# Cross-attention and feed-forward on eight cores: Q products of 512 columns, V product rounds as own steps, feed-forward weights in four loads, new orders

## The chip, the cores and the metric
The kernel runs on the 8 cores of one Trainium2 chip. Each core takes 2 of the 16 batches (2 x 128 tokens) and works alone; no data passes between cores. The metric is device time in microseconds (us) of the slowest core. The five engines of a core are TensorE (PE in the rows; PEld is its weight load), VectorE (DVE), ScalarE (ACT), GpSimd (POOL) and SyncE (SP, which issues most DMAs).

## The reference
For x and a context of 16 x 128 x 1024 floats:

```python
def attention(xn, ctx):                      # 32 query heads, 8 key/value heads of 32
    Q, K, V = xn @ Wq + bq, ctx @ Wk + bk, ctx @ Wv + bv
    w = softmax(Q K^T / sqrt(32))            # per head, 128 x 128 per batch
    return (w V) @ Wo + bo
x = x + attention(layernorm(x), ctx)
x = x + scale * (ei(layernorm(x)) @ kernel)  # ei: last 20% of the columns times -4
```

Wq, Wo and kernel are 1024 x 1024, Wk and Wv 1024 x 256.

## The kernel before, in words
**Number form.** The products of K, V, Q and the output projection are made from 32-bit values that are each split in a high part (rounded by ScalarE, `split_hi`) and a low part (the difference, by VectorE or GpSimd, `split_lo`). A product is then three: high x high, high x low, low x high (`TERMS`). Scores and the sums over V are plain 32-bit products, each of which is two products in the trace (x32 in it for the 16 of one scores step, x64 for the 32 of one round of V sums). The feed-forward uses 16-bit halves of x and 16-bit weights.

**Stages on TensorE.** `kv_chunk(k)` multiplies K and V for one eighth of the 1024 inputs; `transpose_x(b)` turns the normalised x of batch b. `q_steps(j, g, k0, k1)` makes Q for half j (0 or 1) and group g (0 to 3) over inputs k0 to k1: at each k three products of 256 columns (both batches side by side) into one bank. `scores(grp)`, grp 0 to 3 over (j, b), writes four banks; then, for each of the 16 units n (4 to a group), VectorE finds the row maxima (`row_max`), ScalarE the exponentials and their sums (`exps`, 4 ACTIVATE each), VectorE the reciprocals (`recip`), GpSimd multiplies (`normalise`), VectorE turns the result (`turn_p`). `attend(grp)` sums over V in two rounds r of 32 small products and `y_out` splits the sums. `project(b, h, k0, k1)` is the output projection (3 products of 512 columns at each k), `transpose_x2` and `ffn` the rest. ScalarE's `q_out(j, g)` takes Q from its bank, adds the bias, writes it to `q_s`, and frees the bank.

**What sets the order.** Everything is written out by hand: each engine walks a table of steps (`PE_STEPS`, `ACT_STEPS`, `DVE_STEPS`, `POOL_STEPS`, `SP_STEPS`) in order, and waits with semaphores on the others. No scheduler moves anything. A late step holds up all that stands behind it on its engine. The weights come through six buffers of 4 KB a partition (`raw`), so SyncE's `load_raw(i)` waits until the chunk that had the buffer six loads earlier is split. Chunks 17 to 24 are Wo. `turn_v` issues six DMAs that turn V over the partitions; `attend(0)` waits for them. GpSimd issues the load of the feed-forward weights.

Of the kernel before, what the change touches and what calls it, by code (L numbers as in the profile page):

```python
# [3 lines left out]
F32 = mybir.dt.float32  # L4
# [42 lines left out]
def raw_order():  # L47
# [15 lines left out]
N_UNIT = len(UNITS)  # L63


FFN_COLS = (((0, HALF), (HALF, D)), ((0, HALF), (HALF, D - P), (D - P, D)))
FFN_FIRST = (0, len(FFN_COLS[0]))
N_WARM = 48
# [23 lines left out]
    ("split_hi", 0), ("split_hi", 1), ("split_hi", 2), ("split_hi", 3), ("xt_out", 0), ("split_hi", 4),  # L92
    ("split_hi", 5), ("split_hi", 6), ("split_hi", 7), ("split_hi", 9), ("split_hi", 8), ("xt_out", 1),
    ("k_out", 0), ("split_hi", 10), ("split_hi", 11), ("k_out", 1), ("split_hi", 12), ("split_hi", 13),
    ("split_hi", 14), ("q_out", 0, 0), ("split_hi", 15), ("q_out", 0, 1), ("q_out", 0, 2), ("split_hi", 16),
    ("q_out", 0, 3), ("split_hi", 17), ("exps", 0), ("exps", 1), ("exps", 2), ("q_out", 1, 0), ("exps", 3),
    ("q_out", 1, 1), ("split_hi", 19), ("split_hi", 18), ("exps", 4), ("exps", 5), ("exps", 6), ("exps", 7),
    ("y_out", 0), ("q_out", 1, 2), ("q_out", 1, 3), ("split_hi", 20), ("exps", 8), ("exps", 9), ("exps", 10),
    ("exps", 11), ("y_out", 1), ("split_hi", 21), ("split_hi", 23), ("exps", 12), ("exps", 13), ("y_out", 2),
    ("split_hi", 22), ("exps", 14), ("split_hi", 24), ("exps", 15), ("y_out", 3), ("x2t_out", 0),  # L100
# [4 lines left out]
    ("x_stats", 0), ("x_norm", 0), ("split_lo", 0, 0, 1), ("split_lo", 1, 0, 1), ("split_lo", 2, 0, 1),  # L105
    ("x_stats", 1), ("split_lo", 4, 0, 1), ("split_lo", 5, 0, 1), ("x_norm", 1), ("split_lo", 6, 0, 1),
    ("xt_out", 0), ("split_lo", 7, 0, 1), ("split_lo", 9, 0, 1), ("xt_out", 1), ("split_lo", 8, 1, 2),
    ("split_lo", 10, 0, 1), ("split_lo", 11, 1, 2), ("split_lo", 11, 0, 2), ("v_out", 0),
    ("split_lo", 12, 0, 2), ("split_lo", 14, 0, 2), ("split_lo", 15, 0, 2), ("split_lo", 13, 1, 2),
    ("v_out", 1), ("split_lo", 15, 1, 2), ("row_max", 0), ("row_max", 1), ("row_max", 2), ("recip", 0),  # L110
    ("row_max", 3), ("recip", 1), ("recip", 2), ("turn_p", 0), ("recip", 3), ("turn_p", 1), ("turn_p", 2),
    ("row_max", 4), ("row_max", 5), ("turn_p", 3), ("recip", 4), ("row_max", 6), ("row_max", 7), ("recip", 5),
    ("split_lo", 18, 1, 2), ("recip", 6), ("turn_p", 4), ("turn_p", 5), ("recip", 7), ("turn_p", 6),
    ("y_out", 0), ("turn_p", 7), ("row_max", 8), ("row_max", 9), ("split_lo", 20, 0, 2), ("recip", 8),
    ("row_max", 10), ("row_max", 11), ("recip", 9), ("split_lo", 20, 1, 2), ("recip", 10), ("turn_p", 8),
    ("turn_p", 9), ("recip", 11), ("y_out", 1), ("turn_p", 10), ("turn_p", 11), ("row_max", 12),
# [46 lines left out]
def attention_ffn(nc, kvx, x, wq, cols, wo, bo, ffn_w, out):  # L163
# [149 lines left out]
    def q_count(j, g):  # L313
        return j * G + g + 1
# [595 lines left out]
```

## Time and profile before

| | us |
|---|---|
| median of 2 runs | 109.01 (107.83 to 110.2) |
| the profiled execution, its own time | 108.51 |
| span of its slowest core (core 1) | 106.4 |
| spans of the eight cores | 102.3 to 106.4 |
| TensorE busy | 99.8 (94%) |
| VectorE, ScalarE, GpSimd busy | 68.5, 56.9, 44.5 |

The span runs from a core's first to its last instruction; the rest of the execution's time lies around it. Busy shares are averages over the stages. A busy TensorE is not TensorE at its peak, since its products overlap.

### The profile page before, as it was taken

How to read it: one execution, taken by the hardware profiler on the slowest of the kernel's cores; microseconds unless marked ns; L12 is line 12 of the kernel's file. 1: busy time of each engine (PE TensorE's matmuls, PEld its weight loads, DVE VectorE, ACT ScalarE, POOL GpSimd, SP SyncE). 2: the span in 40 equal slices, each digit the busy share in tenths (PEclk: the TensorE clock that was granted, in tenths of full speed). 3: DMA queues.
4: the chain of work that ended last, by engine and by line, in shares of the span. 5: the costliest groups of instructions: out<-in, count | busy, mean ns of one | idle time of the engine just before them, and what ended most of it. 6: DMA issues, size and time to landing. Idle time of an engine off the chain costs nothing.

```text
span 106.4 us, 2877 instructions; the slowest of 8 cores (102.3 to 106.4 us)
## 1 busy us (share of the span) xinstructions
PE 99.8 (94%) x1184; PEld 83.7 (79%) x1184; DVE 68.5 (64%) x123; ACT 56.9 (54%) x176; POOL 44.5 (42%) x44
## 2 busy tenths in 40 slices
PE   4999999999999999994899999999999999999990
PEld 4999979989999999892697777688877885464470
DVE  0067589939942782687744878987997749847221
ACT  4024666389907989999616998899102012012000
POOL 2002440060790598798880397170998100200000
PEclk9999999999999999999669999999999999999999
DMA  1989999999996099999314000992000000020222
GB/s 55 213 250 298 304 317 302 320 357 322 342 300 233 3 186 320 226 283 325 156 12 191 0 6 0 330 394 74 0 0 6 0 0 6 0 99 0 99 99 99
DMA packets 6428, 17.35 MB, mean 163 GB/s; under 512 B 656, under 2 KB 1168, under 8 KB 6416
## 3 DMA queue, kind: packets, MB, share of 16 engines
q1 hardware_dynamic: 5376, 15.08, 46.5%
q0 software_dynamic: 1040, 2.10, 6.4%
q8 instruction: 9, 0.15, 0.5%
q14 instruction: 3, 0.02, 0.1%
HBM read 14.29 MB, written 1.05 MB: 144 GB/s over the span
## 4 chain that ended last, share of the span: by engine, by line
PE 81%; DMA 10%; issue 2%; SPq 2%; DVE 1%; ACT 1%
PE bank L737 23%; PE bank L806 22%; PE bank L839 13%; DMA kvx_raw<-kvx 10%; PE bank L783 9%; PE bank L756 4%; PE bank L676 3%; PE bank L682 3%; PE bank L822 2%; SPq L331 2%; DVE kvx_s L525 1%; PE bank L717 1%; SPq L323 1%; ACT kvx_s L453 1%; DVE x L633 0%
## 5 line engine op out<-in xcount | busy, mean ns | idle before, releaser
L737 PE MATMUL bank<-xt,wq_s 128*128 128x256 f32 x192 | 25.1, 292 | 0.2 <-issue 0.2
L737 PEld LDWEIGHTS bank<-xt,wq_s 128*128 128x128 f32 x192 | 24.3, 200 | 1.0 <-issue 0.8
L481 ACT ACTIVATE pr<-bank,nb 128x128 f32<-128x128 f32 x64 | 22.8, 437 | 1.5 <-DVE nb L571 1.5
L408 POOL TENSOR_TENSOR pr<-pr,rsum 128x512 f32<-128x512 f32 x16 | 18.1, 1134 | 13.0 <-DVE rsum L578 12.9
L481 ACT ACTIVATION_READ_ACCUMULATOR pr<-bank,nb 128x1 f32 x64 | 17.3, 277 | 0.0
L806 PE MATMUL bank<-wo_a,qy 128*128 128x512 f32 x60 | 15.4, 400 | 0.0
L839 PE MATMUL bank<-ffn_s,xnt 128*128 128x512 f16 (+2 forms) x80 | 14.2, 337 | 0.0
L806 PEld LDWEIGHTS bank<-wo_a,qy 128*128 128x128 f32 x60 | 10.9, 188 | 2.9 <-issue 0.6
L571 DVE TENSOR_REDUCE nb<-bank 128x4 f32<-128x512 f32 x16 | 10.3, 672 | 3.7 <-PE bank L756 3.7
L839 PEld LDWEIGHTS bank<-ffn_s,xnt 128*128 128x128 f16 x80 | 7.2, 98 | 6.7 <-issue 0.5
L453 ACT ACTIVATE kvx_s<-kvx_raw 128x768 fp32r<-128x768 f32 (+2 forms) x9 | 7.0, 775 | 9.7 <-DMA kvx_raw<-kvx 9.6
L396 POOL TENSOR_TENSOR wq_s<-raw,wq_s 128x512 fp32r<-128x512 f32 x6 | 8.8, 1478 | 7.3 <-ACT wq_s L453 7.3
L587 DVE STREAM_TRANSPOSE pt<-pr 128x512 f32<-128x512 f32 x16 | 10.5, 681 | 0.0
L532 DVE BATCH_NORM_STATS2 st<-x 128x6 f32<-128x512 f32 x8 | 5.3, 690 | 7.8 <-DMA x<-x 7.6
L525 DVE TENSOR_TENSOR wq_s<-raw,wq_s 128x512 fp32r<-128x512 f32 (+1 forms) x9 | 7.8, 897 | 3.5 <-ACT wq_s L453 3.5
L848 PE MATMUL bank<-ident 128*128 128x128 f32 x48 | 8.1, 353 | 1.6 <-POOL ident L380 1.6
L453 ACT ACTIVATE wq_s<-raw 128x1024 fp32r<-128x1024 f32 x8 | 8.4, 1060 | 2.1 <-DMA raw<-wq 2.1
L386 POOL TENSOR_TENSOR rstd<-ve,minus_half 128x1 f32<-128x1 f32 x4 | 2.2, 557 | 17.1 <-DVE ve L541 17.1
L848 PEld LDWEIGHTS bank<-ident 128*128 128x128 f32 x48 | 7.9, 189 | 1.6 <-POOL ident L380 1.6
L806 PE MATMUL bank<-wo_b,qy 128*128 128x512 f32 x36 | 8.9, 393 | 0.0
L676 PE MATMUL bank<-kvx_s 128*128 128x256 f32 x48 | 8.6, 290 | 0.3 <-DVE kvx_s L525 0.3
L496 ACT ACTIVATE xnt<-bank 128x512 f16<-128x512 f32 x4 | 2.2, 594 | 12.3 <-PE bank L822 12.3
(50 smaller groups left out, 139.3 us busy)
## 6 DMA issues: line engine op xcount, KB each, us to landing
raw<-wq SPq DMA_DIRECT2D x8, 512.0 KB, 14.4
raw<-wo SPq DMA_DIRECT2D x8, 512.0 KB, 6.4
kvx_raw<-kvx SPq DMA_DIRECT2D x7, 384.0 KB, 10.6
ffn_s<-ffn_w POOLq DMA_DIRECT2D x1, 2048.0 KB, 8.2
x<-x SPq DMA_DIRECT2D x2, 512.0 KB, 7.6
out<-x SPq DMA_DIRECT2D x3, 256.0 KB, 2.0
bo_s<-bo SPq DMA_DIRECT2D x1, 512.0 KB, 8.9
v_turned<-v_s SPq DMA_DIRECT2D x2, 192.0 KB, 6.8
```

Of the source, the lines that this page charges most:

```text
L408: pool.tensor_tensor(pr[n % PR][:, :, :], pr[n % PR][:, :, :], rsum[n % 2][:, :].unsqueeze(2).broadcast_to([P, G, P]), ALU.mult).then_inc( ...
L453: act.activation(hi, whole, ACT.Copy).then_inc(raw_hi, 1)
L481: last = act.activation(pr[n % PR][:, g, :], score[n % U4][:, g * P:(g + 1) * P], ACT.Exp, bias=nb[n % U4][:, g:g + 1], accum_out=sums[n % ...
L525: dve.tensor_tensor(lo[:, cols], whole[:, cols], hi[:, cols].bitcast(F32), ALU.subtract).then_inc(raw_lo_dve, 1)
L571: dve.tensor_reduce(nb[n % U4][:, :], score[n % U4][:, :].rearrange("p (g k) -> p g k", g=G), AX, ALU.max, negate=True).then_inc(neg_max_r ...
L587: dve.transpose(pt[n // U4 % 2][:, n % U4, :, :], pr[n % PR][:, :, :]).then_inc(pt_ready, 1)
L676: return pe.matmul(k_bank[j][:, 0:TOK], kvx_s[:, k, w_part, TOK + j * P:TOK + (j + 1) * P], kvx_s[:, k, c_part, 0:TOK], start=k == 0 and ( ...
L737: last = pe.matmul(q_bank[j][g][:, 0:TOK], wq_s[j][:, k // 2, w_part, k % 2, g * P:(g + 1) * P], xt[:, k, x_part, :], start=k == 0 and (w_ ...
L783: last = pe.matmul(y_tile[:, :, r * HD:(r + 1) * HD], v_rows, pt[grp % 2][rows, u, :, keys:keys + HD], start=t == 0, stop=t == U4 - 1)
L806: last = pe.matmul(o_bank[b][h][:, :], qy[:, j, g, y_part, b * P:(b + 1) * P], wo_part(k, w_part)[:, h * HALF:(h + 1) * HALF], start=k == ...
L839: last = pe.matmul(ffn_bank[b][i][:, 0:c1 - c0], xnt[b][:, part, k, :], ffn_s[:, k, c0:c1], start=k == 0 and part == HI, stop=k == KC - 1 ...
L848: pe.transpose(x_t[1][:, 0:P], ident[:, :], ident[:, :])
```

## The change
Five things, and new tables of steps for all five engines.

1. **Q products.** The high and low parts of x lie side by side, so high weights x (high, low) is now one product of 512 columns. Low weights x high stays one of 256. A bank's first half then holds high x high + low x high, its second half high x low.
2. **Q on the way out.** ScalarE's `q_out` reads the second half with the bias and signals `q_half`; a new step `q_out` of VectorE adds the first half and signals `q_ready`, for which TensorE waits.
3. **Rounds of the V sums.** `attend(grp)` is now two steps, `attend(grp, 0)` and `attend(grp, 1)`. For the last group the second round goes to banks 2 and 3 and no longer waits for the first, and `y_out(3)` is done in halves on ScalarE and VectorE.
4. **Feed-forward weights** are loaded in four DMAs of 512 KB, issued at four places of GpSimd's order; `ffn` waits for each as it comes to it.
5. `transpose_x2` waits for both halves of `y_out(3)`; the warming products write another bank.

```diff
-                    for w_part, x_part in TERMS:
-                        if j == 0 and k == 0 and g >= 2 and (w_part, x_part) == TERMS[0]:
-                            pe.wait_ge(xt_ready, 2 * NB - 1 + g - 2)
...
-                        if w_part == LO:
-                            wait_split(pe, chunk, part=k % 2)
-                        last = pe.matmul(q_bank[j][g][:, 0:TOK],
...
+                    w = wq_s[j][:, k // 2, :, k % 2, g * P:(g + 1) * P]
+
+                    def whole():
+                        return pe.matmul(q_bank[j][g][:, :], w[:, HI, :], xt[:, k, :, :].rearrange("p a t -> p (a t)"),
+                                         start=k == 0, stop=k == KC - 1)
+
+                    if k < KC - 1:
+                        whole()
+                    wait_split(pe, chunk, part=k % 2)
+                    last = pe.matmul(q_bank[j][g][:, 0:TOK], w[:, LO, :], xt[:, k, HI, :], start=False, stop=False)
+                    if k == KC - 1:
+                        last = whole()
```

ScalarE's and VectorE's `q_out`, and GpSimd's load:

```diff
-                act.activation(q_s[:, j, g, HI, :], q_bank[j][g][:, 0:TOK], ACT.Identity,
-                               bias=bq_d[:, m:m + 1]).then_inc(q_ready, 1)
+                act.activation(q_s[:, j, g, HI, :], q_bank[j][g][:, TOK:2 * TOK], ACT.Identity,
+                               bias=bq_d[:, m:m + 1]).then_inc(q_half, 1)
...
+            def q_out(j, g):
+                dve.wait_ge(q_half, q_count(j, g))
+                dve.tensor_tensor(q_s[:, j, g, HI, :], q_bank[j][g][:, 0:TOK], q_s[:, j, g, HI, :],
+                                  ALU.add).then_inc(q_ready, 1)
...
-            def load_ffn():
+            def load_ffn(i):
                 pool.wait_ge(q_done, J * G)
-                pool.dma_start(ffn_s[:, :, :], ffn_w.rearrange("(k p) n -> p k n", p=P)).then_inc(ffn_loaded, 16)
+                k0, k1 = 2 * i, 2 * i + 2
+                pool.dma_start(ffn_s[:, k0:k1, :], ffn_w[k0 * P:k1 * P, :].rearrange("(k p) n -> p k n", p=P)).then_inc(
+                    ffn_loaded[i], 16)
```

The rounds, and of the tables one line of GpSimd's as it is now:

```diff
-            def attend(grp):
+            def attend(grp, r):
...
+                if r == 0:
+                    pe.wait_ge(pt_ready, U4 * (grp + 1))
...
+                elif grp < LAST:
+                    pe.wait_ge(pv_half, grp + 1)
+                pair = bank_pair[1] if grp == LAST and r else bank_pair[3]
...
+    ("split_lo", 22, 1, 2), ("load_ffn", 0), ("normalise", 14), ("normalise", 15), ("add_bo", 0),
+    ("load_ffn", 1), ("add_bo", 1), ("inv_std", 2), ("load_ffn", 2), ("load_ffn", 3), ("inv_std", 3),)
```

**What moved on TensorE, around the first V sums** (L783, now L831). L737 are the Q products of before, L778 and L784 those of the change; L756 and L802 are scores, L806 and L854 the output projection. Before:

```order
L737 MATMUL bank<-xt,wq_s_51 128x256 x21
L783 MATMUL bank<-pt_61,v_s 32x4x32 x8
L783 MATMUL bank<-pt_61,v_turned 32x4x32 x24
L783 MATMUL bank<-pt_61,v_s 32x4x32 x8
L783 MATMUL bank<-pt_61,v_turned 32x4x32 x24
L737 MATMUL bank<-xt,wq_s_51 128x256 x21
L756 MATMUL bank<-k_s,q_s 128x128 x16
L806 MATMUL bank<-wo_a,qy 128x512 x3
```

Now:

```order
L784 MATMUL bank<-xt,wq_s_51 128x256 x2
L778 MATMUL bank<-xt,wq_s_51 128x512
L831 MATMUL bank<-pt_61,v_s 32x4x32 x8
L831 MATMUL bank<-pt_61,v_turned 32x4x32 x24
L831 MATMUL bank<-pt_61,v_s 32x4x32 x8
L831 MATMUL bank<-pt_61,v_turned 32x4x32 x24
L802 MATMUL bank<-k_s,q_s 128x128 x16
L854 MATMUL bank<-wo_a,qy 128x512 x12
```

The 21 Q products that stood between the first V sums and the third scores stand ahead of both now, so V sums and scores follow each other at once. The second V sums come after 12 products of the projection; before after 3.

**What moved on ScalarE, at the second group's exponentials** (`exps` 4 to 7, L481, now L498; `q_out` is L472, now L489; `y_out` L489, now L508). Before:

```order
L481 ACTIVATE pr_57,sums_108<-bank,nb_104 128x128 x4
L481 ACTIVATE pr_58,sums_109<-bank,nb_105 128x128 x4
L481 ACTIVATE pr_59,sums_108<-bank,nb_106 128x128 x4
L481 ACTIVATE pr_60,sums_109<-bank,nb_107 128x128 x4
L489 ACTIVATE qy<-bank 128x2x4x64
L472 ACTIVATE q_s<-bank,bq_d 128x256 x2
```

Now:

```order
L498 ACTIVATE pr_57,sums_108<-bank,nb_104 128x128 x4
L498 ACTIVATE pr_58,sums_109<-bank,nb_105 128x128 x4
L489 ACTIVATE q_s<-bank,bq_d 128x256
L498 ACTIVATE pr_59,sums_108<-bank,nb_106 128x128 x4
L498 ACTIVATE pr_60,sums_109<-bank,nb_107 128x128 x4
L489 ACTIVATE q_s<-bank,bq_d 128x256
L508 ACTIVATE qy<-bank 128x2x4x64
```

One of the last two `q_out` moved in among the exponentials, the other ahead of `y_out`. On VectorE (its row maxima, L603, and its turns, L619; L597 is the new `q_out`, L610 the reciprocals, L550 `split_lo`) the same stretch reads now:

```order
L603 TENSOR_REDUCE nb_106<-bank 128x4
L610 RECIPROCAL rsum_110<-sums_108 128x4
L603 TENSOR_REDUCE nb_107<-bank 128x4
L619 STREAM_TRANSPOSE pt_61<-pr_60 128x512
L610 RECIPROCAL rsum_111<-sums_109 128x4
L550 TENSOR_TENSOR wo_a<-raw_67,wo_a 128x512
L619 STREAM_TRANSPOSE pt_62<-pr_57 128x512
```

The turn of unit 3 (`pt_61<-pr_60`), for which the first V sums wait, stands behind the reciprocal of unit 4 (`rsum_110<-sums_108`) and one more row maximum; before it stood ahead of both.

## Rows read from the trace of the kernel before

**Rows 1.** The profile's page: its head and TensorE's and the others' busy time.

```profile
span 106.4 us, 2877 instructions; the slowest of 8 cores (102.3 to 106.4 us)
...
PE 99.8 (94%) x1184; PEld 83.7 (79%) x1184; DVE 68.5 (64%) x123; ACT 56.9 (54%) x176; POOL 44.5 (42%) x44
```

**Rows 2.** Spans and mean granted clock by core; cores 0, 1 and 4.

```profile
core 0: 102.5 us, clock 1.000
core 1: 106.4 us, clock 0.983
...
core 4: 104.8 us, clock 0.984
```

**Rows 3.** The chain of waits of core 1: start us, duration us, what.

```profile
23.98 11.74 PE bank L737 x96
...
43.47 1.41 PE bank L756 x32
44.89 2.70 PE bank L737 x21
...
47.59 1.12 PE bank L783 x64
...
49.17 1.75 issue
...
52.39 3.81 PE bank L737 x21
...
56.20 1.10 PE bank L756 x32
...
69.14 9.75 PE bank L806 x42
...
89.13 5.63 PE bank L839 x26
...
103.92 0.35 DVE x L633
```

**Rows 4.** Core 1 by stretches: busy us (instructions) by engine, PEclk, DMA share, GB/s.

```profile
46.00:47.00 1.00, 1.00 (x11) 1.00 (x10) 0.87 (x2) 1.00 (x8) 1.00 (x2) 1.00 1.04 281
...
49.00:50.00 1.00, 0.17 (x9) 0.00 (x0) 0.52 (x1) 1.00 (x8) 0.98 (x1) 1.00 0.97 377
...
53.00:54.00 1.00, 1.00 (x7) 1.00 (x7) 0.94 (x2) 0.03 (x1) 1.00 (x1) 0.50 0.00 0
```

**Rows 5.** The page's parts 3 and 6: the instruction queue; the feed-forward weights' load.

```profile
q8 instruction: 9, 0.15, 0.5%
...
ffn_s<-ffn_w POOLq DMA_DIRECT2D x1, 2048.0 KB, 8.2
```

**Rows 6.** Core 1 in order of time: the first exponential on ScalarE, with its idle time.

```profile
37.61 0.37 ACT L481 ACTIVATE pr<-bank,nb 128x128 f32<-128x128 f32 x1 [0.44 <-DVE nb L571]
```

**Rows 7.** Core 1: the reciprocals on VectorE after the exponentials of units 4 and 7.

```profile
47.37 0.18 DVE L578 RECIPROCAL rsum<-sums 128x4 f32<-128x4 f32 x1 [0.50 <-ACT pr L481]
...
51.56 0.18 DVE L578 RECIPROCAL rsum<-sums 128x4 f32<-128x4 f32 x1
```

**Rows 8.** Groups of instructions on core 1, shapes apart: busy us, mean ns | idle before.

```profile
L587 DVE STREAM_TRANSPOSE pt<-pr 128x512 f32<-128x512 f32 x16 | 10.5, 681 | 0.0
L571 DVE TENSOR_REDUCE nb<-bank 128x4 f32<-128x512 f32 x16 | 10.3, 672 | 3.7 <-PE bank L756 3.7
...
L453 ACT ACTIVATE wo_a<-raw 128x1024 fp32r<-128x1024 f32 x5 | 5.4, 1118 | 0.0
...
L472 ACT ACTIVATE q_s<-bank,bq_d 128x256 f32<-128x256 f32 x8 | 4.0, 496 | 5.8 <-PE bank L737 5.7
...
L525 DVE TENSOR_TENSOR wq_s<-raw,wq_s 128x1024 fp32r<-128x1024 f32 x1 | 1.2, 1218 | 0.0
L420 POOL DMA_DIRECT2D ffn_s<-ffn_w x1 | 1.1, 1102 | 0.0
...
L565 DVE TENSOR_TENSOR v_s<-bank,cols_s 128x256 f32<-128x256 f32 x2 | 0.8, 418 | 0.0
```

More of the change, by code:

```diff
@@ L91 @@
-ACT_STEPS = (
[L92 to L100, printed above, removed]
+    ("inv_std", 0), ("split_lo", 4, 0, 1), ("inv_std", 1), ("split_lo", 7, 0, 1), ("split_lo", 9, 0, 1),
@@ L236, in attention_ffn @@
     assert cursor[0] <= nc.sbuf_usable_end, (cursor[0], nc.sbuf_usable_end)
[L238 to L240 removed]
+    bank_pair = [nc.alloc_psum_tensor(f"bank{2 * i}", [P, 2, HALF], F32) for i in range(4)]
+    bank = [bank_pair[i // 2][:, i % 2, :] for i in range(8)]
     k_bank, v_bank, x_t = bank[0:2], bank[2:4], bank[6:8]
@@ L254, in attention_ffn @@
     out_stored = [sem(f"out_stored{b}") for b in range(NB)]
-    const_loaded, bo_loaded, ffn_loaded = sem("const_loaded"), sem("bo_loaded"), sem("ffn_loaded")
+    const_loaded, bo_loaded = sem("const_loaded"), sem("bo_loaded")
+    ffn_loaded = [sem(f"ffn_loaded{i}") for i in range(FFN_LOADS)]
     const_made = sem("const_made")
@@ L314, in q_count, with y_count, y_last @@
         return j * G + g + 1
+    def y_count(b, j):
+        grp = GROUPS.index((b, j))
+        return grp + 1 + (grp == LAST)
+    def y_last(r):
+        pair = bank_pair[1] if r else bank_pair[3]
+        return pair[:, :, 0:2 * P].rearrange("p i (g r q) -> p i g r q", g=G, r=2)[:, :, :, r, :]
     block = nc.Block()
@@ L646, in _ @@
                     v_out(*i)
+                elif step == "q_out":
+                    q_out(*i)
                 elif step == "row_max":
@@ new lines, in attend @@
+                if r == 0:
+                    pe.wait_ge(pt_ready, U4 * (grp + 1))
+                    if grp == 0:
+                        pe.wait_ge(q_ready, q_count(0, G - 1))
+                        pe.wait_ge(v_moved, 16 * 2 * (U4 - 1))
+                    wait(pe, y_ready, grp)
+                elif grp < LAST:
+                    pe.wait_ge(pv_half, grp + 1)
+                pair = bank_pair[1] if grp == LAST and r else bank_pair[3]
+                for t in range(U4):
+                    for h in range(2):
+                        i = 2 * h + r
+                        rows = slice(i * HD, (i + 1) * HD)
+                        keys = (i + t) % U4 * HD
+                        for u in range(U4):
+                            cols = slice((j * U4 + u) * HD, (j * U4 + u + 1) * HD)
+                            v_rows = v_s[rows, b, cols] if t == 0 else v_turned[rows, t - 1, b, cols]
+                            y_tile = pair[u * HD:(u + 1) * HD, h, 0:2 * P].rearrange("p (g q) -> p g q", g=G)
+                            last = pe.matmul(y_tile[:, :, r * HD:(r + 1) * HD], v_rows,
+                                             pt[grp % 2][rows, u, :, keys:keys + HD],
+                                             start=t == 0, stop=t == U4 - 1)
@@ L788, in project @@
+                last.then_inc(pv_half if r == 0 else pv_done, 1)
             def project(b, h, k0, k1):
```

197 lines of the change are left out of this document (97 added, 100 removed).

## The prediction

> **What bounds the kernel now.** First the page's head: the slowest core spans 106.4 us and TensorE is busy for 99.8 of them [rows 1]. Then the list of cores: core 0 needs 102.5 at a full clock, core 1 106.4 at 0.983 [rows 2]. What parts them is in the chain of waits: on core 1 TensorE goes from product to product from 23.98 us on, with one hole, 1.75 us of "issue" at 49.17 [rows 3]. It lies inside the first V sums, where no semaphore is waited for. By stretches, TensorE is nearly idle in 49 to 50 and granted half its clock in 53 to 54 [rows 4]; 21 Q products that take 2.70 us before the hole take 3.81 after it [rows 3]. The mean clock of 0.983 is 1.7% of 106.4 lost at half speed over twice that time: 3.6 us at 1.2 GHz, some 1.8 us of work lost. So core 1 pays 1.75 + 1.8 = 3.55, nearly all of the 3.9 between it and core 0.
>
> What the hole waits for must be TensorE's own instructions. They come by a queue of their own, 9 packets, 0.15 MB [rows 5], so 16 KB each; the page counts 1184 products and as many weight loads [rows 1], so 64 bytes each and about 256 instructions, some 127 products with their loads and a few waits, to a packet. The hole lies after 468 products (48 warming, 96 of K and V, 16 turns of x, 171 of Q, 64 of scores, 73 of V sums). When it begins the DMA engines are full, 1.04 busy at 46 and 0.97 at 49 [rows 4]. I read it as a packet that came late behind the weights.
>
> All sums are for core 1 against this execution's own 108.51 (span 106.4 and 2.1 around it), 0.5 below the median of 109.01.
>
> **Q products.** Before, 96 took 11.74: 122 ns each, three to a step 367. A 512-column product of the same number form takes 232 (9.75 for 42) [rows 3]. A step is now 232 + 122 = 354, and 64 steps save 64 x 13 = **0.83 us**. Ends: nothing, if the two kinds mixed do no better than three of 256; 1.8 us if the 512s ran at the feed-forward's 216.5 (5.63 for 26 [rows 3]). I take 0.83, the row with the same form. By the rule in the Trainium skill (TensorE: Matmul & The Clock Gate, Back-to-back issue gap), columns at 2.4 GHz and 2.5 ns a product, the change would save one 2.5 in three, 0.16 us in all; the row of 122 ns for 256 columns, where that rule has 109, speaks against it.
>
> **Start.** The first K/V work goes ahead of the turned x, and the first Wq chunk is split whole on VectorE (1.22) instead of in halves on two engines [rows 8]. Both lie before 23.98, where transfers and TensorE keep pace. I take 0; ends -0.7 and +0.9, about one such operation either way.
>
> **Q on the way out.** 0.50 on ScalarE, now 0.42 more on VectorE (nearest row: V's way out, two operands, 256 columns) [rows 8]: 8 x 0.42 = 3.3 us on VectorE. Where a later step stands between, it is hidden. At scores 0: 32 steps of 0.354 from 23.98 end at 35.31, one more step at 35.66, and the fourth head's products come some 0.8 into the scores, at 36.5; Q is out at 35.31 + 0.50 + 0.42 and two hand-offs, 36.4. Hidden, by 0.1.
>
> **First V sums and third scores.** This is where the orders bite. With scores 0 (1.1), 20 steps (7.1), scores 1 (1.4 as before) and 11 steps (3.9), TensorE reaches the V sums at 49.15, all Q done. Before, that much was done at 47.59 plus 21 products, 50.2: it is 1.0 ahead [rows 3]. ScalarE is not. Both splits of chunks 16 and 17 now stand before the first exponential, which began at 37.61 after 0.44 of idling [rows 6]; 35.4 + 0.5 + 2 x 1.12 [rows 8] gives 38.1, 0.45 later. One `q_out` more stands among units 4 to 7: another 0.45. Exponentials are 1.40 a unit (47.37 to 51.56 is three) [rows 7], so unit 7 ends at 51.5 + 0.9 = 52.4. Then:
> - V sums 0 wait for the turn of unit 3, now behind unit 4's reciprocal (47.4 + 0.45) and one row maximum (0.67): 47.85 + 0.18 + 0.67 + 0.68 = 49.4 [rows 7, 8]. TensorE waits 0.25.
> - They take 2.3 (two rounds of 1.12), to 51.7. Scores 2 need unit 7's exponentials: wait 0.7. Their fourth head needs Q out through two engines, 52.4 + 0.5 + 0.42 + hand-offs = 53.5: wait 0.3. Before, both waits were covered by the 21 Q products: scores 2 began at 56.20 [rows 3].
> - Twelve projection products (2.8) end at 56.65; V sums 1 wait for VectorE's Q, split of y (0.7, as a turn), two maxima and two turns, 56.9: 0.25. V sums 2 wait likewise behind the next split of y, a maximum and two turns: 63.9 against 63.1, 0.8.
>
> Together **2.3 us** of new waits. Below, 0, if VectorE and ScalarE run as early as TensorE; above, 3.5, if every order costs one more operation. From V sums 3 on, the exponentials are about 4 us earlier than before, and TensorE has its work in hand: 0. GpSimd issues four loads for one, 3 x 1.10 = 3.3 us more [rows 8], in gaps that its later work leaves: 0.
>
> **The late packet.** The same count, twice 468 instructions and some 20 waits, is reached after about 465 products now, 113 of 128 into the first V sums. But these are dense: 14 Q products and 113 small ones, 1.7 + 2.2 = 3.9 us, lie between it and the packet before; before it was 5.8 us. So TensorE comes to the edge at 51.4 with less time for the packet, while bo, the turned V and four Wo chunks are now issued in one row from about 36 us and keep the DMA engines full to about 50. Ends: 0, as on core 0, and 1.75 + 1.9 = 3.65. I take core 1's 1.75 again; of that the waits for scores 2 cover 1.0, so **0.75** shows. Half clock follows as before (1.8, the same); of its loss the later waits (0.25 and 0.8) take up 1.05. The Trainium skill (Runtime: NRT & Kernel Launch, Instruction fetch mechanics) has 16 KiB blocks of 256 instructions, whose edge is "mostly hidden"; the size agrees with the rows, the 1.75 us hole does not.
>
> **Sum.** -0.83 (Q) + 2.3 (waits) + 0.75 (packet) - 1.75 (the hole there was) - 1.05 (half clock spent in waits) = -0.6. 108.51 - 0.6 = **107.9 us**, 1% under the median: no change that can be told.
>
> **Rivals.**
> - *The edge is quiet.* The packet comes in time on all cores and the clock stays up. For it: core 0 had neither hole nor half clock. Against: core 4 has the half clock as well [rows 2], and the result is the slowest core's. -0.83 + 2.3 - 1.75 - 1.8 = -2.1: 106.4. Chance 0.20.
> - *The new waits are not there*, since the other engines run as early as TensorE, and the clock stays up too: -0.83 - 1.75 - 1.8 = -4.4, 104.1. For it: nothing held TensorE at scores 2 before. Against: ScalarE's order, worked out above. Chance 0.10.
> - *The packet comes at its latest.* A stall of 3.65 at the edge, of which 1.0 is covered, and the idle stretch brings a second one at half clock (1.8): -0.83 + 1.25 + 2.65 - 1.75 + 1.8 = +3.1: 111.6, slower. It decides at about 2.5 us of stall in one place. For it: less run-up, engines full. Chance 0.13.
> - *Feed-forward weights late.* The last two loads stand behind `inv_std(2)`, about 85 us; if a 512 KB load needs as long as the 2 MB one did, 8.2 us [rows 5], the fifth input of the feed-forward, due at about 91, waits 2.4: 110.3. Against: a quarter of the bytes. Chance 0.07.
> - *The change does not do what it says*, because ScalarE's and VectorE's new orders shift the bound to them altogether: by the same sum with waits of 3.5, 109.1; it falls within the forecast's range.
>
> The forecast has 0.50; its own range is 106.8 to 109.6. Over all, 105.2 to 111.4 leaves out most of the third case and of the second. A measurement here tells about 2% from no change: faster is under 106.8, slower over 111.2. Faster 0.30 (the first two cases), slower 0.14, same 0.56.
>
> **What would show it.** Q steps: chains of Q products at about 354 ns a pair. Waits: TensorE's waits at the first V sums and the third scores name VectorE's turned probabilities, ScalarE's exponentials and VectorE's Q, about 1.2 us together, and about 1 at the next two V sums. Packet: "issue" inside the first V sums, then a clock of 0.5. Wrong it would be if TensorE never waits from 49 to 64 us, if the hole falls elsewhere, or if the half-clock stretch is missing on the slowest core.

## The result: 4.4% slower, and the profile after

| | before | after |
|---|---|---|
| median, runs side by side | 110.28 us (107.83 to 116.66, 10 runs) | 113.34 us (112.2 to 113.66, 11 runs) |
| profiled execution, its own time | 108.51 us | 112.72 us |
| its slowest core | core 1, 106.4 us, clock 0.983 | core 7, 110.6 us, clock 0.954 |

The ratio of the times is **1.044, interval 1.035 to 1.053**. Ratios compare only runs in the faster of two states that a kernel's executions show, medians are of all runs (here 3.06 us, 2.8%, apart). The forecast was 107.9 us with a range of 105.2 to 111.4, so the time lies outside it, on the slower side.

The page of the changed kernel: the head, and of the 40 slices (2.8 us each) TensorE's busy tenths and the granted clock. These answer to [rows 1].

```profile
span 110.6 us, 2766 instructions; the slowest of 8 cores (107.6 to 110.6 us)
...
PE   4999979999999999990499999999999999999990
...
PEclk9999999999999999999555699999999999999999
```

TensorE was idle for about one and a half slices, from 49.6 to 53.7 us, and the clock was reduced for about four. Before, the slowest core had one short hole and 3.6 us at 1.2 GHz. The list of cores answers to [rows 2]:

```profile
core 3: 107.6 us, clock 0.966
...
core 7: 110.6 us, clock 0.954
```

A mean of 0.954 over 110.6 us is 4.6% lost at half speed: 10.2 us at 1.2 GHz, 5.1 us of work at most. Which semaphore ended the idle time is in TensorE's waits (engine, line, what was waited for: total us, times, longest us), first of core 3, then of core 7:

```profile
PE bank L831 <- DVE pt L619: 2.5, 1, 2.5
```

```profile
PE bank L831 <- DVE pt L619: 4.1, 1, 4.1
```

L831 is the V sums, L619 VectorE's turn of the probabilities. The eight cores have this wait at 2.5 to 4.4 us, all in the same place. The prediction had 0.25 there. VectorE is not the cause, though. SyncE's own timeline on core 3 (start us, us, engine and line, transfer, count) has this:

```profile
38.46 0.57 SPq L361 DMA_DIRECT2D v_turned<-v_s  x1
39.08 0.57 SPq L366 DMA_DIRECT2D bo_s<-bo  x1
39.69 8.53 SPq L352 DMA_DIRECT2D raw<-wo  x6
```

The last of the six moves that turn V, then bo, and only then the Wo chunks, chunk 19 first, at 39.69. SyncE had also stood still ahead of them. It issued chunk 18 at 29.21 and the first move of V at 35.33; between them it waited for V, whose second half VectorE writes at 34.89:

```profile
SPq L360 <- DVE v_s L590: 5.8, 1, 5.8
```

This wait is 5.8 to 6.9 us on all eight cores, and everything behind `turn_v` in SyncE's table inherits it. The chain of waits of core 3 from 39.69 on (start us, us, what):

```profile
39.69 7.98 DMA raw<-wo
...
47.69 0.04 ACT wo_a L470
...
48.66 0.83 ACT pr L498 x5
...
50.93 0.63 DVE pt L619
...
51.60 1.34 PE bank L831 x64
```

Chunk 19 took 7.98 us to land. ScalarE stood at its split (L470) meanwhile, with the exponentials of units 4 to 7 (L498) behind it in its table. Its own waits on core 3, and on core 7:

```profile
ACT wo_a L470 <- DMA raw<-wo: 2.8, 1, 2.8
```

```profile
ACT wo_a L470 <- DMA raw<-wo: 4.5, 1, 4.5
```

The turn of unit 3 stands behind unit 4's reciprocal on VectorE, so the late exponentials of unit 4 reach TensorE through it. Before, ScalarE waited for no Wo chunk at all. The same stretch of SyncE in the kernel before, core 1, shows why: two Wo chunks were issued ahead of the turned V, and bo only after another. SyncE did not wait for V there: chunk 19 had to wait for its buffer until 35.34, and by then V was nearly there. It landed at 41.3.

```profile
35.34 0.80 SPq L338 DMA_DIRECT2D raw<-wo  x2
36.19 0.58 SPq L346 DMA_DIRECT2D v_turned<-v_s  x1
...
41.12 0.61 SPq L338 DMA_DIRECT2D raw<-wo  x1
41.77 0.44 SPq L352 DMA_DIRECT2D bo_s<-bo  x1
```

The stall then costs a second time. Stretches of core 7 (busy us by engine, PEclk, DMA share, GB/s) answer to [rows 4]:

```profile
50.00:51.00 1.00, 0.00 (x0) 0.00 (x0) 0.00 (x0) 1.00 (x3) 0.00 (x0) 1.00 1.15 299
52.00:53.00 1.00, 0.00 (x0) 0.00 (x0) 0.73 (x3) 1.00 (x7) 0.47 (x1) 0.76 1.07 320
53.00:54.00 1.00, 0.30 (x16) 0.31 (x24) 0.97 (x4) 1.00 (x6) 0.64 (x2) 0.50 0.92 303
...
61.00:62.00 1.00, 1.00 (x4) 0.71 (x4) 1.00 (x3) 1.00 (x8) 0.00 (x0) 0.50 0.00 0
```

TensorE does nothing in 50 to 51, the clock falls within 52 to 53, before TensorE has work again (at 53.70), and is still 0.50 at 61, although TensorE is busy from 54 on (0.87 or more of each microsecond to 57).

**The account.** Core 7 after against core 1 before, in us: the stall 4.1 in place of the hole of 1.75 (+2.35). Half clock 10.2 in place of 3.6, but 1.2 of the 10.2 fall into the stall, so the work lost is 4.5 in place of 1.8 (+2.7). Scores 1 take 1.10 where they took 1.41 (-0.3). Q products -0.5: with the same steps in the same order, 20 of them take 7.15 to 7.26 here and 7.37 to 7.38 with three products of 256 (f1, below), 6 to 11 ns a step. Together +4.25, and the spans differ by 4.2.

### The profile page after: what moved, and what is told of

It is laid out like the page before. It is cut to its first block, busy times and chain, and to the rows that moved or that the text cites. A ratio compares the mean times of both kernels' runs of the same rounds, so it can differ in the third digit from the quotient of the medians.

```text
span 110.6 us, 2766 instructions; the slowest of 8 cores (107.6 to 110.6 us)
## 1 busy us (share of the span) xinstructions
PE 100.8 (91%) x1120; PEld 80.2 (73%) x1120; DVE 73.0 (66%) x133; ACT 57.1 (52%) x177; POOL 44.9 (41%) x44
## 3 DMA queue, kind: packets, MB, share of 16 engines
HBM read 14.29 MB, written 1.05 MB: 139 GB/s over the span
## 4 chain that ended last, share of the span: by engine, by line
PE 64%; DMA 18%; SPq 7%; DVE 3%; ACT 3%; issue 2%; ACTq 0%
PE bank L854 22%; PE bank L884 13%; DMA kvx_raw<-kvx 11%; PE bank L831 10%; DMA raw<-wo 8%; PE bank L778 6%; PE bank L784 3%; PE bank L717 3%; PE bank L802 3%; SPq L361 3%; PE bank L723 2%; SPq L345 2%; SPq L360 2%; PE bank L867 2%; ACT pr L498 1%
## 5 line engine op out<-in xcount | busy, mean ns | idle before, releaser
L422 POOL TENSOR_TENSOR pr<-pr,rsum 128x512 f32<-128x512 f32 x16 | 18.7, 1175 | 12.7 <-DVE rsum L610 12.7
L498 ACT ACTIVATE pr<-bank,nb 128x128 f32<-128x128 f32 x64 | 22.7, 406 | 2.2 <-DVE nb L603 2.1
L778 PE MATMUL bank<-xt,wq_s 128*128 128x512 f32 x64 | 22.5, 398 | 0.0
L784 PE MATMUL bank<-xt,wq_s 128*128 128x256 f32 x64 | 16.8, 280 | 0.0
L854 PE MATMUL bank<-wo_a,qy 128*128 128x512 f32 x60 | 16.5, 425 | 0.0
L498 ACT ACTIVATION_READ_ACCUMULATOR pr<-bank,nb 128x1 f32 x64 | 15.7, 246 | 0.0
L854 PEld LDWEIGHTS bank<-wo_a,qy 128*128 128x128 f32 x60 | 11.8, 204 | 3.3 <-issue 0.8
L778 PEld LDWEIGHTS bank<-xt,wq_s 128*128 128x128 f32 x64 | 11.7, 188 | 2.6 <-DVE q_s L597 0.3
L470 ACT ACTIVATE kvx_s<-kvx_raw 128x768 fp32r<-128x768 f32 (+2 forms) x9 | 6.9, 773 | 11.1 <-DMA kvx_raw<-kvx 11.0
L784 PEld LDWEIGHTS bank<-xt,wq_s 128*128 128x128 f32 x64 | 12.1, 188 | 0.5
L603 DVE TENSOR_REDUCE nb<-bank 128x4 f32<-128x512 f32 x16 | 10.5, 674 | 1.6 <-PE bank L802 1.6
L619 DVE STREAM_TRANSPOSE pt<-pr 128x512 f32<-128x512 f32 x16 | 10.9, 694 | 0.5 <-POOL pr L422 0.5
L550 DVE TENSOR_TENSOR wq_s<-raw,wq_s 128x512 fp32r<-128x512 f32 (+1 forms) x12 | 9.4, 819 | 1.6 <-ACT wq_s L470 1.6
L717 PE MATMUL bank<-kvx_s 128*128 128x256 f32 x48 | 9.3, 302 | 1.3 <-POOL kvx_s L410 0.8
L410 POOL TENSOR_TENSOR kvx_s<-kvx_raw,kvx_s 128x768 fp32r<-128x768 f32 x3 | 5.5, 1842 | 10.2 <-ACT kvx_s L470 10.2
L854 PE MATMUL bank<-wo_b,qy 128*128 128x512 f32 x36 | 9.3, 399 | 0.0
L470 ACT ACTIVATE wq_s<-raw 128x1024 fp32r<-128x1024 f32 x8 | 8.4, 1059 | 1.6 <-DMA raw<-wq 1.6
L831 PE MATMUL bank<-pt,v_turned 32*32 32x128 f32 x384 | 8.5, 306 | 0.0
```

Of the source, the lines that this page charges most:

```text
L422: pool.tensor_tensor(pr[n % PR][:, :, :], pr[n % PR][:, :, :], rsum[n % 2][:, :].unsqueeze(2).broadcast_to([P, G, P]), ALU.mult).then_inc( ...
L470: act.activation(hi, whole, ACT.Copy).then_inc(raw_hi, 1)
L498: last = act.activation(pr[n % PR][:, g, :], score[n % U4][:, g * P:(g + 1) * P], ACT.Exp, bias=nb[n % U4][:, g:g + 1], accum_out=sums[n % ...
L550: dve.tensor_tensor(lo[:, cols], whole[:, cols], hi[:, cols].bitcast(F32), ALU.subtract).then_inc(raw_lo_dve, 1)
L603: dve.tensor_reduce(nb[n % U4][:, :], score[n % U4][:, :].rearrange("p (g k) -> p g k", g=G), AX, ALU.max, negate=True).then_inc(neg_max_r ...
L619: dve.transpose(pt[n // U4 % 2][:, n % U4, :, :], pr[n % PR][:, :, :]).then_inc(pt_ready, 1)
```

## The experiments

The theory: SyncE's new order makes Wo chunk 19 late, ScalarE stands before it, and everything else follows from that. Its rivals: VectorE's new order (unit 3's turn behind unit 4's reciprocal) is what makes TensorE wait; the packet of TensorE's instructions is late anyway; Q through two engines costs more than it gives. Each set of kernels ran beside the kernel before on one chip. Its medians there were 109.13 us (the runs `a1`, `a2`, `b1`, `b2`), 110.41 (`a3`, `c2`, `c3`, `c4`) and 109.88 (`d1`, `d2`, `e1`, `f1`). Where no ratio is told, there is none.

### Two Wo chunks ahead of the turned V (a1_wo_first)

```diff
 SP_STEPS (after)
-    ("load_raw", 18), ("turn_v",), ("load_bo",), ("load_raw", 19), ("load_raw", 20),
+    ("load_raw", 18), ("load_raw", 19), ("load_raw", 20), ("turn_v",), ("load_bo",),
```

> The changed kernel, with the loads of Wo chunks 19 and 20 issued before the turned V and bo, as before the change; all else as changed. In the profile of the changed kernel chunk 19 landed at 47.7 us, ScalarE idled 2.8 us for it on core 3, and TensorE waited 2.5 (core 3) to 4.1 us (core 7) at the first V sums for VectorE's turn, then ran 6.8 to 10.2 us at half clock. Theory 'late chunk' (the order of SyncE's loads made chunk 19 late and ScalarE stood behind it): ScalarE's wait falls below 0.5 us, TensorE's wait at the first V sums below 1 us, and the kernel gains 3 to 5 us on the changed one, to about 108 to 110 beside a kernel before at 110. Rival 'no cover' (with all Q products ahead of the V sums TensorE waits there whatever the loads do): the wait stays at 2 us or more and the gain is under 1 us. Rival 'Q on the way out' (the new additions on VectorE are what delays the turns): no gain either.

Measured: 107.81 us (107.0 to 109.53, 5 runs), **0.986 of the kernel before, interval 0.973 to 1.000**. The changed kernel itself has 1.044; these two moved entries are worth the whole loss, with 5 runs here and 11 of the changed kernel. On core 3, in SyncE's timeline, chunk 19 now goes out at 29.62 and the turned V stands behind the chunks. TensorE's wait at the V sums is what VectorE's order alone makes:

```profile
29.62 0.33 SPq L352 DMA_DIRECT2D raw<-wo  x1
...
35.09 0.59 SPq L360 DMA_DIRECT2D v_turned<-v_s  x1
```

```profile
PE bank L831 <- DVE pt L619: 0.7, 1, 0.7
```

ScalarE waits for no Wo chunk. What made chunk 19 late is shown by its time from issue to landing, on core 3 of the changed kernel and then of a1:

```profile
DMA to landing us min/median/max: 8.0/8.0/8.0
```

```profile
DMA to landing us min/median/max: 7.9/7.9/7.9
```

The transfer takes as long as before; it is issued 10.1 us earlier. Over the eight cores chunk 19 goes out at 39.7 to 41.5 and lands at 47.7 to 50.5 in the changed kernel, against 29.6 to 31.2 and 35.6 to 40.6 in a1. So the lateness is almost all at the issue: SyncE's wait for V, then seven issues of 0.6 us.

Seven of the eight cores hold the full clock (spans 102.8 to 105.2). Core 3, at 0.984 of 104.4, loses 1.7 to the clock and 0.7 to the wait.

### SyncE's order alone, on the kernel before (b2_sp_only)

```diff
 SP_STEPS (before)
-    ("load_raw", 18), ("load_raw", 19), ("load_raw", 20), ("turn_v",), ("load_raw", 21), ("load_bo",),
+    ("load_raw", 18), ("turn_v",), ("load_bo",), ("load_raw", 19), ("load_raw", 20), ("load_raw", 21),
```

> The kernel before with one part of the change alone: the six DMAs of the turned V and bo are issued ahead of the loads of Wo chunks 19 and 20, all else as before. 'Late chunk': chunk 19 lands at about 47 instead of 41 us here too, ScalarE, which splits it ahead of the exponentials of unit 4, idles about 3 us, and everything behind is late. The turn of unit 3 stands ahead of unit 4's reciprocal here, so the first V sums are not held; the third scores (56 us) have 4 us of room. So the loss is 0 to 2 us, against 3 to 5 if the lateness alone were enough whatever the order of TensorE and VectorE. If the order of loads does not matter at all: no difference and no idling of ScalarE.

Measured: 113.42 us (111.79 to 114.44, 4 runs) beside 109.13. That is as slow as the changed kernel, with none of its other parts. There is no ratio; the slowest run of the kernel before in that set was 109.91 and the fastest here 111.79. SyncE waits 5.8 to 7.6 us for V here too. The place of the loss depends on the core. Core 5's waits on ScalarE and TensorE, then core 3's chain:

```profile
ACT wo_a L453 <- DMA raw<-wo: 4.8, 1, 4.8
```

```profile
PE bank L756 <- ACT pr L481: 2.2, 3, 0.9
```

```profile
49.56 1.12 PE bank L783 x64
...
50.72 0.42 PE bank L783 x9
51.14 2.22 issue
53.36 1.93 PE bank L783 x55
```

On core 5 chunk 19 is late, and TensorE waits 2.2 in three pieces at the third scores; that it is not more I put down to the 21 Q products which this kernel still has ahead of them. On core 3 it is the packet: a hole of 2.22, again after 73 products of the V sums, where [rows 3] had 1.75. The clock is 0.954 on both. Core 3's hole and lost work are 2.2 + 5.1 = 7.3 against 1.75 + 1.8, which is 3.7 more; its span of 110.1 is 3.7 over 106.4. The loss was expected to be much smaller than this, so the order of seven DMAs hurts in two ways: by the chunk, and by the packet beside it. Six cores have a hole of 0.8 to 2.5 here; in the kernel before six had one of 0.3 to 1.8.

### Unit 3's turn ahead of unit 4's reciprocal (a3_turn_first)

```diff
 DVE_STEPS (after)
-    ("row_max", 6), ("recip", 4), ("row_max", 7), ("turn_p", 3), ("recip", 5),
+    ("row_max", 6), ("turn_p", 3), ("recip", 4), ("row_max", 7), ("recip", 5),
```

> The changed kernel, with only VectorE's turn of unit 3 moved ahead of the reciprocal of unit 4 (and of the row maximum behind it), as it stood before the change. Chunk 19 is as late as in the changed kernel. Theory 'late chunk, two doors': ScalarE still stands behind the chunk, so the first V sums start on time (wait below 0.6 us instead of 2.5 to 4.1), but the third scores, which need the exponentials of units 4 to 7, take up the wait: the stall moves there, 2 us or more, and the kernel gains under 2 us on the changed one's 113.3. Rival 'the turn's place is the fault': the gain is 3 us or more.

Measured: 113.03 us (112.81 to 113.26, 4 runs), ratio 1.048, interval 1.044 to 1.051. The wait at the first V sums is gone from all cores' lists, but the time stays. Core 3's waits:

```profile
PE bank L829 <- issue: 2.1, 1, 2.1
...
PE bank L800 <- ACT pr L496: 0.6, 1, 0.6
```

The stall moved: from the start of the V sums to the packet inside them (1.0 to 2.9 us on seven cores), and to the third scores (0.6 to 1.7 on seven), which wait for the exponentials that chunk 19 still holds up. VectorE's order is not the cause of the loss.

### bo behind chunk 20 (c4_bo_behind)

```diff
 SP_STEPS (after)
-    ("turn_v",), ("load_bo",), ("load_raw", 19), ("load_raw", 20),
+    ("turn_v",), ("load_raw", 19), ("load_raw", 20), ("load_bo",),
```

> The changed kernel, with only the load of bo moved from ahead of chunk 19 to behind chunk 20; the six DMAs of the turned V, with their wait for V, stay ahead. It divides the lateness of chunk 19 (landing 47.7 to 49.8 against 37.5 to 38.0 us with chunks first). If bo's 512 KB in the way is a good part, chunk 19 lands 2 to 3 us earlier and the kernel gains 1.5 to 3 us on 113.3. If SyncE's standing in line (V ready only at 35.3, then six issues of 0.6 us) is all of it, the gain is under 1 us.

Measured: 112.38 us (111.76 to 113.57, 4 runs) beside 110.41. Core 3's waits:

```profile
PE bank L831 <- issue: 1.9, 1, 1.9
...
PE bank L831 <- DVE pt L619: 0.6, 1, 0.6
```

The V sums start on time now on most cores, yet seven of the eight have a hole of 1.5 to 3.6 us at the packet. Core 1, which had none, spans 103.8 at the full clock. Chunk 19 goes out as late as in the changed kernel (39.3 to 42.1 us), since SyncE waits 5.5 to 8.3 us for V, but lands in 4.3 to 6.7 us instead of 7.2 to 9.8: at 43.7 to 47.9, on average 3.4 earlier than in the changed kernel and 7.1 later than in a1. So bo is about a third of its lateness, and what stands ahead of the chunk at the issue the rest. The median stays 2 us over that of the kernel before. The packet becomes the bound as soon as the stall ahead of it no longer gives it time; the packets' own transfers, further down, bear this out.

### ScalarE's split of chunk 19 behind two units of exponentials (a2_split19_later)

```diff
 ACT_STEPS (after)
-    ("split_hi", 18), ("split_hi", 19), ("exps", 4), ("exps", 5), ("q_out", 1, 2),
+    ("split_hi", 18), ("exps", 4), ("exps", 5), ("split_hi", 19), ("q_out", 1, 2),
```

> The changed kernel, with only ScalarE's split of chunk 19 moved from ahead of the exponentials of unit 4 to behind those of unit 5; the loads are issued as changed, so chunk 19 lands as late as there. If the damage is that ScalarE stands in line behind the chunk ('late chunk', by its queue), the exponentials of unit 4 begin at about 45.6 us, the wait at the first V sums falls below 1 us, and the gain is 2 to 4.5 us, nearly that of the other run. If instead the chunk itself is what is missed downstream (projection products wait for it), or the transfers as such slow everything down, the gain is under 1 us.

Measured: 109.83 us (109.23 to 110.31, 4 runs), ratio 1.010, interval 1.001 to 1.020. SyncE's order is that of the changed kernel, and chunk 19 is just as late, but ScalarE asks for it later. About three quarters of the loss go (0.010 left of 0.044). The chain of core 3:

```profile
49.70 1.19 PE bank L830 x64
...
50.93 0.93 PE bank L830 x48
51.87 1.46 issue
53.33 0.68 PE bank L830 x16
```

What is left is a hole after 64 + 48 = 112 products of the first V sums, where the prediction had put it (113). Seven cores have it, 0.4 to 1.5 us in their waits, and no core holds the full clock. It comes after 464 products of the program: 48 warming, 96 of K and V, 16 turns, 128 of Q, 64 of scores, 112.

### The packet's edge at another place: 20 products more ahead (c2_edge_earlier), 14 fewer (e1_edge_later)

```diff
 c2: on a2_split19_later          e1: on a1_wo_first
-N_WARM = 48                     -N_WARM = 48
+N_WARM = 40                     +N_WARM = 34
+N_SHORT = 14
+for _ in range(N_SHORT):
+    pe.matmul(q_bank[0][1][:, 0:16], ident[:, :], ident[:, 0:16], start=True, stop=True)
```

> The changed kernel with ScalarE's split of chunk 19 moved behind unit 5 (as in the run with that move alone, 109.8 us, where all cores but one showed a hole of 0.6 to 1.7 us before product 464, in the first V sums, and all of them 3.4 to 6.8 us at half clock), and in addition 14 short products (two each in the trace, 16 columns) and 40 instead of 48 warming ones: 20 products more ahead of everything. Theory 'late packet': the edge of the instruction packet falls 20 products earlier in the work, the run-up to it has 34 Q products instead of 14, some 3.5 us more time, so the hole is gone on nearly all cores, most of the half clock with it, and the kernel gains 1.5 to 3 us on 109.8 less up to 0.5 us for the start. If the hole stays at the same place in the V sums (now product 484), it is not the packet.

> The run with loads first, with 34 warming products instead of 48 and nothing else changed: 14 products fewer ahead of everything, so the packet edge falls 14 products later in the work, at the 127th of the 128 products of the first V sums, and the edge before it at their first. The run-up between the edges is then 2.3 us of dense products instead of 3.9. Theory 'late packet': a hole again before product 464, counted from the program's start, on all cores, 1 to 3 us long, longer by about 1.5 us than with 48, half clock on most, and 2 to 4 us slower than 107.8. Rival 'the hole belongs to the V sums themselves': it stays 112 products into them, with its size of 0 to 0.7 us, and the time changes by less than 1 us.

The chains of waits, core 0 of c2 and then core 4 of e1:

```profile
56.39 0.66 PE bank L831 x28
57.05 1.49 issue
58.53 0.84 PE bank L831 x36
```

```profile
51.09 1.19 PE bank L831 x64
...
52.32 1.14 PE bank L831 x62
53.46 1.00 issue
```

With 20 products more ahead the hole comes after 64 + 28 = 92 products of the V sums, with 14 fewer after 126. Both times it is again after 464 of the program. The hole is bound to the count of TensorE's instructions, not to a place in the work or a semaphore, which the prediction had only argued.

That it waits for a packet of instructions is in the traces as well. Core 0 of c4, its chain, and then the instruction queue from 54 to 56 us (packets, MB, share of 16 engines):

```profile
53.99 3.58 issue
```

```profile
q8 instruction: 1, 0.02, 5.0%
```

No packet of this queue moves there from 38 to 54 us. This one starts at 54.5 and takes 1.6 us (5.0% of 16 engines over 2 us), and the products go on at 57.57. On one core each of the kernel before, a2, c2, d1, e1 and c4 the products go on 1.0 to 1.7 us after the packet is in. Core 1 of c4, without a hole, had its packet in at about 51.4, a good microsecond before its 464th product ended. In the changed kernel (core 7) the packet came from 50 to 51, inside the stall: this is how the stall covered it.

As versions both disappoint. c2: 114.32 us (114.09 to 114.57, 4 runs), ratio 1.060, interval 1.056 to 1.064, since its filling was costly. The hole is left on three cores of eight (1.5, 1.1, 0.2), where a2 had it on seven. Core 3's first rows on TensorE:

```profile
1.56 6.15 PE L897 MATMUL bank<-ident 128*128 128x16 f32 x28 [1.56 <-POOL ident L394]
7.55 6.64 PE L893 MATMUL bank<-ident 128*128 128x128 f32 x38
```

Each short product is two of 220 ns, for 16 columns, while the 48 warming products of 128 columns of the changed kernel take 6.96 us, 145 ns each. The first Q product comes at 27.8 to 29.0 us, in a2 at 22.7 to 24.2: about 5 us late. e1: 109.55 us (107.56 to 111.08, 11 runs), ratio 1.001, interval 0.991 to 1.011; the hole appeared on two cores of eight, 1.0 and 0.5, where a hole of 1 to 3 us on all was expected. The place was right and the size was not: less work between the edges (2.3 us for 3.9) did not make the hole longer. Against a1 (0.986) no loss can be told, as the intervals overlap.

### Both cures and the filling (c3_best)

The order of a1, the turn of a3, and the 20 products of c2.

> The changed kernel with Wo chunks 19 and 20 loaded first (107.8 us alone), the turn of unit 3 ahead of unit 4's reciprocal, and the 20 products more at the start: the two remaining stalls of the first V sums (0.7 us of waiting for the turn, and the packet's hole of up to 0.7 on three cores) should go. Expected 106 to 107.5 us, a ratio to the kernel before of about 0.97 to 0.985. If the turn's place only hands the wait on to the third scores, the gain on 107.8 is under 0.5 us.

Measured: 113.54 us (112.11 to 114.59, 4 runs) beside 110.41. Seven cores hold the clock at 0.999 or 1.000, and still span 107.2 to 108.1, because the filling delays the start; core 0 has a hole of 1.8 and spans 109.9. A clean clock was bought for more than it is worth.

### Q products of 512 columns alone (b1_q512_only), and everything but them (f1_q256_new_orders)

```diff
 b1: on the kernel before; f1 is the reverse, on a1_wo_first
-  three products of 256 columns; ScalarE's q_out signals q_ready
+  one of 512 and one of 256; ScalarE's q_out signals q_half, VectorE's q_out adds the first half
```

> The kernel before with one part of the change alone: Q products of 512 and 256 columns and Q's halves added by VectorE, with the orders of before (VectorE's eight additions put in where ScalarE's halves come). By the prediction's price, 64 steps of 354 for 367 ns: 0.8 us faster, waits unchanged, so a ratio of about 0.99. If the additions on VectorE are the cause of the loss (rival 'Q on the way out'), this is slower than before by 1 us or more, with TensorE waiting at scores or V sums. It also moves the edge of the instruction packet, so the hole in the first V sums may come or go: 1.8 to 3.5 us either way on single cores.

> The run with loads first, with the Q products undone: three of 256 columns a step, Q written by ScalarE alone, no additions on VectorE; the new orders stay. It prices part 1 and 2 of the change in the orders made for them. A step takes 348 ns with them in the profile of the changed kernel (0.23 + 0.12) and 367 before, so undoing costs 64 x 0.019 = 1.2 us; VectorE's 8 additions (0.42 each) go, which returns 0.3 to 0.5 us at the third scores. Expected 0.5 to 1.2 us slower than 107.8. Because 64 products more stand ahead of the V sums, the packet edge falls early in them (the 52nd product) with a long run-up, so no hole: that returns up to 0.7 us on the cores that had one.

b1: 110.49 us (108.19 to 111.2, 4 runs) beside 109.13. f1: 108.98 us (108.06 to 110.25, 10 runs), ratio 1.003, interval 0.996 to 1.010. Waits on TensorE in b1, core 5:

```profile
PE bank L770 <- DVE q_s L572: 1.0, 1, 1.0
...
PE bank L746 <- DVE q_s L572: 0.4, 1, 0.4
```

The pair saves about 0.5 us of products, by the 20 steps told above. The first Q product behind the first scores (L746) gives 0.4 back on every core, waiting for VectorE's `q_out`; of the rest, four cores lose 0.9 to 1.0 at the third scores (L770), also for VectorE's Q, and four have the packet's hole, 0.5 to 1.7. With the new orders but without the 512s, f1 has 1.003, beside 0.996 to 1.001 for the three kernels of its set that have them (d1, d2, e1), so no gain can be told there; a1, in another set, has 0.986. The slowing by 0.5 to 1.2 us that was expected of f1 is not shown and not excluded. That a saving vanishes because TensorE arrives sooner at a point that ScalarE and VectorE set is my reading, and not shown. One core of f1 had a hole after all, of 1.0 us, at product 468.

### Two more attempts at a faster version (d1_turn_first, d2_start)

d1 is a1 with the turn of a3. d2 adds at the start: VectorE splits K/V chunk 7, and chunk 8, the first of Wq, goes in halves to VectorE and GpSimd.

> The changed kernel with Wo chunks 19 and 20 loaded first (107.8 us alone, ratio 0.986) and the turn of unit 3 ahead of unit 4's reciprocal; no products added. Theory: the 0.7 to 0.9 us for which TensorE waited at the first V sums for the turn goes, the third scores take some of it back (0.3 to 0.5 us), net gain 0 to 0.5 us. The packet's hole can grow, since TensorE comes to the edge 0.7 us earlier: 0.5 to 1.5 us on most cores, with half clock on some, which would make it no better or 1 us worse than 107.8. The run before with the late loads and this move had holes of 1.3 to 3.2 us there.

> As the run with loads first and the turn first, and at the start VectorE takes the low parts of K/V chunk 7 from GpSimd (0.96 for 1.84 us) and the first Wq chunk is split in halves on VectorE and GpSimd, as before the change. In the run with loads first TensorE waited 1.15 us before product 140 or 152 for GpSimd's split and up to 0.9 us at product 161 for the whole split of Wq on three to five cores. Both should go: Q starts 0.7 to 1.2 us earlier on those cores, and the kernel gains 0.5 to 1.2 us on its neighbour, to about 106 to 107. If the start is bound by the transfers, nothing.

d1: 109.01 us (107.2 to 116.81, 14 runs), ratio 0.996, interval 0.988 to 1.004. d2: 108.92 us (107.19 to 116.92, 12 runs), ratio 1.001, interval 0.995 to 1.007. Neither can be told from the kernel before. In d1 six cores have the packet's hole, 0.7 to 2.3. In d2 the V sums' wait is gone but for 0.2 on one core; core 0 waits 0.3 for exponentials at the third scores, and cores 1 and 5 have the packet's hole, 1.3 and 0.7. So no version beats the kernel before beyond doubt. a1 comes nearest, and its interval touches 1.

## Why the prediction was wrong, step by step

- **V sums 0: the step that failed.** The prediction had TensorE there at 49.15 us, with a wait of 0.25. It arrived at about 49.1 (core 3 is busy for 1.14 of the two microseconds from 48 to 50), so its own pace was right; the wait was 2.5 to 4.4. The sum followed ScalarE through its operations (35.4, 38.1, 47.4, 52.4) and let each input be there. The text itself says that bo, the turned V and four Wo chunks are issued in one row from 36 us, but it used that only for the packet. It followed that row to one reader, TensorE's instruction queue, and not to ScalarE, whose wait for chunk 19 it put at nothing without a reason. Chunk 19, issued at 39.69 behind SyncE's wait for V and seven DMAs, landed at 47.7 (core 3); before, it was issued at 35.34 and landed at 41.3 (core 1). That is shown by a1, b2 and a2.
- **The other new waits** (0.7 + 0.3 at scores 2, 0.25 and 0.8 later) hardly came in the changed kernel: 0.3 on one core, since the stall gave the other engines time. a1, with the chunk in time, prices the term: 0.6 to 0.7 at the V sums, where 0.25 was said, nothing over 0.2 elsewhere. With the turn first (d1, d2) it is 0.2 to 0.3 at scores 2. So of the 2.3 forecast about 0.6 to 0.9 is there.
- **The packet.** That it is one, and at which product, was right: after 112 of the V sums' 128, where 113 was said, and bound to the count by c2 and e1. In the changed kernel it did not show, since it landed during the stall. Its size was forecast at 1.75 (0.75 of it uncovered); where it showed it went up to 3.6 (c4); the upper end had been 3.65.
- **Half clock: mis-sized.** The prediction took one stretch with 1.8 us of loss, of which 1.05 was absorbed. Core 7 lost 4.5 and core 3, with a clock of 0.966 over 107.6, 3.7. How the loss goes with the length of the stall stays open: core 2 waited longest, 4.4, and lost 3.5 (0.968 of 110.2). On core 2 the clock still stood at 1.00 in 53 to 54, with TensorE idle, while on core 7 it fell within 52 to 53. Together with the wait this is the whole error: 4.1 - 0.25 of wait and 4.5 - 0.75 of half clock, less the 2.05 of later waits and 0.75 of packet that did not come, is +4.8; Q at -0.5 for -0.83 adds 0.3, scores 1 take 0.3 off. Forecast and profiled time differ by 4.8.
- **Q products: -0.83, really about -0.5.** A step saves 6 to 11 ns by the 20 steps between the first two scores, not 13, since the 512s and 256s mixed take 358 to 363 a step there, and three 256s 369. By the rule of the Trainium skill that the prediction weighed (TensorE: Matmul & The Clock Gate, Back-to-back issue gap) 2.5 ns a step, 0.16 in all, would have been saved; the measured saving lies between that and the forecast.
- **Start** (0): the Q steps begin at 23.0 to 24.5 us, before at 23.1 to 24.6. **Q on the way out**: hidden at the first scores, as said; only at the third, and in b1, was it seen. **Feed-forward weights**: a load of 512 KB landed 3.8 us after its issue by the page, where the rival assumed 8.2, and TensorE waits for none:

```profile
ffn_s<-ffn_w POOLq DMA_DIRECT2D x4, 512.0 KB, 3.8
```

- **The chances.** Slower had 0.14, on one mechanism, a stall of over 2.5 us in one place with a second stretch of half clock. A stall of about the size named (3.65) did come, 2.5 to 4.4, but at the start of the V sums and not at the packet's edge inside them, and for another cause. That this rival's 111.6 lies near the measured time is luck. The load that had lost its head start was visible in the order.

## What to carry to other kernels

When loads are reordered on an in-order queue, write down for every buffer who reads it first, when it will ask, and when the load can now land; ask it of each engine, not only of the one you watch. Look also at what the entries ahead of it wait for: here a load that needed nothing stood behind a move that waited 5.8 us for V. An engine table in which a split that depends on memory stands ahead of work that others wait for should keep that split as late as its own reader allows: a2 gave back about three quarters of the loss by that alone. And price a stall of TensorE by what follows it too: here a stall of 4.1 us cost 4.5 more at half clock, and one of 4.4 on another core 3.5.

## What the runs showed that was not expected

- **A hole bound to a count.** TensorE stopped after the same count of products of the program, 464, 465 (b1) or 468 (with three products of 256), on some or most cores of every kernel but the changed one, for 0.2 to 3.6 us. In the changed kernel, with a wait of 2.5 to 4.4 us just ahead, it did not. The Trainium skill (Runtime: NRT & Kernel Launch, Instruction fetch mechanics) has instructions fetched in 16 KiB blocks, which agrees with the profile's 9 packets of 0.15 MB [rows 5]; that the edges are "mostly hidden" does not hold in c4, where the edge costs 1.5 to 3.6 us on seven cores of eight.
- **A small product is not cheap.** 16 columns took 220 ns as a plain 32-bit product at the start of c2, 128 columns 175 ns right behind them and 145 ns in the warming of the changed kernel. What makes the short ones slower was not tried.
- **A load can be late without a slow transfer.** Chunk 19 took 8.0 us from issue to landing in the changed kernel and 7.9 in a1 (core 3), and was there 10 us later. The bytes queued with it matter less: without bo beside it (c4) it landed in 4.3 to 6.7 us instead of 7.2 to 9.8.
